# A decoder layer on one core: the last norm, router and gates of the late units in other FFN tiles, the falling exponents on GpSimd, and the first tile's x2 rest last

### Which function is being tuned?

```
x  = layernorm(x + attn(x))        # k, v, r projections of x mixed with its shifted self, a scan over steps, output product
x  = layernorm(x + wkv(w, u, k=x, v=ctx))   # a second scan over steps; w <= 0 decays per step
x  = layernorm(x + ffn(x))
ffn: logits = x @ router.T;  probs = softmax(logits);  top 8 of 32, renormalised -> gate per token and expert
     sum over 32 experts of gate * ((silu(x @ wg) * (x @ wu)) @ wd)          # inner width 96
```

### What does the change do?

Six edits. (1) VectorE's `norm2` of units 2 and 3 goes from `early(17)` to `late(16)`, router part a from tile 19 to 18, part b from 20 to 19; ScalarE's router exponential and TensorE's `route(1)` go from tile 19 to 18; `turn_gates(1)` stays at 21. (2) `rest_x2(3)` goes from 19 to 20. (3) `center_y(2)` and `center_y(3)` stay at tiles 14 and 15 but stand behind that step's `down`, not ahead of it. (4) The falling exponents `fall` were made on VectorE by a scaling and a scan for each channel group; now VectorE scans a ramp 1, 2, 3, ... once at the start, and GpSimd scales it. (5) The first tile's four products with `x2l`, the rest of x2, come last, each `up` with its wait for `x2l` at that place. (6) The wait for `x2l` ahead of the first tile goes.

```diff
@@ names
-        drop = sb("drop", [P, STEPS])
+        ramp = sb("ramp", [P, STEPS])
@@ gpsimd
-            nc.gpsimd.memset(ones[:, :], 1.0).then_inc(s["pads"], 1)
@@ exp_of_w, behind xup
+                pool.wait_ge(s["ramp"], 2)
+                for c in range(CH):
+                    nc.gpsimd.tensor_scalar(fall[:, c, :], ramp[:, :], xwp[:, c:c + 1], 0.0, ALU.mult,
+                                            ALU.add).then_inc(s["fall"], 1)
@@ shift_x1
-                    pool.wait_ge(s["fall"], 2 * CH)
+                    pool.wait_ge(s["fall"], CH)
@@ scalar, beside
-                if n == 19:
+                if n == 18:
                     exp_ln()
                     router_exp(1)
@@ vector
-            def set_fall():
-                dve.wait_ge(s["pads"], 5)
-                dve.wait_ge(s["ew"], 1)
-                for c in range(CH):
-                    nc.vector.tensor_scalar(drop[:, :], ones[:, :], xwp[:, c:c + 1], None,
-                                            ALU.mult).then_inc(s["fall"], 1)
-                    dve.wait_ge(s["fall"], 2 * c + 1)
-                    nc.vector.tensor_tensor_scan(fall[:, c, :], ones[:, :], drop[:, :], 0.0, ALU.mult,
-                                                 ALU.add).then_inc(s["fall"], 1)
-                    dve.wait_ge(s["fall"], 2 * c + 2)
...
+            nc.vector.memset(ones[:, :], 1.0).then_inc(s["ramp"], 1)
+            dve.wait_ge(s["ramp"], 1)
+            nc.vector.tensor_tensor_scan(ramp[:, :], ones[:, :], ones[:, :], 0.0, ALU.mult,
+                                         ALU.add).then_inc(s["ramp"], 1)
             nc.vector.memset(avg[:, :], 1.0 / DIM).then_inc(s["consts"], 1)
...
             mix(0, 1)
-            set_fall()
             diff(1)
@@ vector, early
-                if n == 17:
-                    norm2(2)
-                    norm2(3)
                 if n == 18:
+                    router_a(1)
                     rest_x2(2)
                 if n == 19:
-                    router_a(1)
+                    router_b(1)
+                if n == 20:
                     rest_x2(3)
-                if n == 20:
-                    router_b(1)
@@ vector, late
+                if n == 16:
+                    norm2(2)
+                    norm2(3)
@@ tensor, up
-                parts = [(k, whi, x_) for k in range(CH) for x_ in (x2h, x2l)]
-                parts += [(k, wlo, x2h) for k in range(CH)]
+                if isinstance(n, int) and n == 0:
+                    parts = [(k, w__, x2h) for w__ in (whi, wlo) for k in range(CH)]
+                    parts += [(k, whi, x2l) for k in range(CH)]
+                else:
+                    parts = [(k, whi, x_) for k in range(CH) for x_ in (x2h, x2l)]
+                    parts += [(k, wlo, x2h) for k in range(CH)]
                 for m, (k, part, x_) in enumerate(parts):
                     a = which * DIM + k * P
+                    if isinstance(n, int) and n == 0 and x_ is x2l:
+                        pe.wait_ge(s["x2l"], 2)
@@ tensor, step
                 down(n - 2, j - 2, hf)
+                if between and n in (14, 15):
+                    center_y(n - 12)
                 up(1, n, j, hf)
@@ tensor, between
-                if n == 14:
-                    center_y(2)
                 if n == 15:
                     variance(1, 2)
-                    center_y(3)
                 if n == 16:
                     variance(1, 3)
-                if n == 19:
+                if n == 18:
                     route(1)
                 if n == 21:
                     turn_gates(1)
@@ tensor, ahead of the first tile
             pe.wait_ge(s["x2h"], 2)
-            pe.wait_ge(s["x2l"], 2)
```

More of the change, by code:

```diff
@@ L152, in build @@
         s_wp = [sem(f"wp{i}_in") for i in range(2)]
-        names = """consts pads zeros cen ew fall keepw wo_ps wo dx rmixed silu_r kvmixed k_proj v_proj r_proj
+        names = """consts pads zeros cen ew ramp fall keepw wo_ps wo dx rmixed silu_r kvmixed k_proj v_proj r_proj
             kept_k kept_v kept_r relu_k e2 e1 e1z e2v num1 den1 rden1 wkv y1 o_proj kept_z x1 xs
```

### What does the profiler show before the change?

One profiled execution on the slowest core, in us unless ns is written; L12 is line 12 of the kernel. 1 busy time (PEld: TensorE's weight loads), 2 busy tenths in 40 slices (PEclk: granted clock), 3 DMA queues, 4 the chain that ended last, 5 costly groups with the idle time before them and its releaser, 6 DMA issues.

```text
span 327.3 us, 3884 instructions
## 1 busy us (share of the span) xinstructions
PE 288.4 (88%) x1214; PEld 228.2 (70%) x1214; DVE 213.5 (65%) x339; ACT 174.0 (53%) x286; POOL 119.9 (37%) x103
## 2 busy tenths in 40 slices
PE   2898788989999898878998949999999999999971
PEld 2777566768888675656886638887778788888841
DVE  5999989799824739799529674456536644444443
ACT  1685665463547593843494715444557544444233
POOL 6833240221323565445223424354333544444200
PEclk9999797979999999999999969999999999999997
DMA  6801000104522213131221314733121433333001
GB/s 181 313 0 50 2 1 0 46 2 166 140 91 65 80 48 98 48 96 49 58 89 48 96 51 136 272 96 98 51 93 48 147 97 96 96 92 116 0 3 64
DMA packets 12833, 27.20 MB, mean 83 GB/s; under 512 B 1488, under 2 KB 4176, under 8 KB 12688
## 3 DMA queue, kind: packets, MB, share of 16 engines
q1 hardware_dynamic: 12288, 26.74, 26.0%
q10 hardware_dynamic: 528, 0.24, 0.3%
HBM read 25.80 MB, written 1.18 MB: 82 GB/s over the span
## 4 chain that ended last, share of the span: by engine, by line
PE 57%; DVE 24%; ACT 12%; issue 4%; DMA 1%; POOL 0%; DVEq 0%; ACTq 0%; POOLq 0%; SPq 0%
PE ps L1195 29%; PE ps L1206 15%; PE ps L1110 5%; ACT L472 2%; DVE ps L851 2%; DVE sg L845 2%; PE ps L1146 2%; PE ps L1310 2%; DVE slot L708 2%; ACT hh L477 2%; ACT L480 2%; DVE slot L680 2%; DMA x<-in_xT 1%; DVE slot L756 1%; PE ps L1060 1%
## 5 line engine op out<-in xcount | busy, mean ns | idle before, releaser
L271 POOL TENSOR_TENSOR wlo<-raw,whi 128x768 fp32r<-128x768 f32 x48 | 92.9, 1934 | 163.1 <-ACT whi L468 143.0
L1195 PE MATMUL ps<-x2h,whi 128*128 128x512 f32 x192 | 77.9, 406 | 1.5 <-DVE x2l L737 1.5
L1195 PE MATMUL ps<-x2l,whi 128*128 128x512 f32 x192 | 76.7, 400 | 0.0
L851 DVE TENSOR_TENSOR ps<-ps,sg 128x512 f32<-128x512 f32 x48 | 33.4, 695 | 49.7 <-PE ps L1195 49.5
L477 ACT ACTIVATE hh<-ps 128x512 fp32r<-128x512 f32 x48 | 28.7, 597 | 69.2 <-DVE ps L851 69.2
L1195 PE MATMUL ps<-x2h,wlo 128*128 128x512 f32 x192 | 60.9, 399 | 1.2 <-POOL wlo L271 1.2
L468 ACT ACTIVATE whi<-raw 128x768 fp32r<-128x768 f32 x48 | 40.4, 841 | 32.9 <-PE ps L1206 31.0
L857 DVE TENSOR_TENSOR hl<-ps,hh 128x512 fp32r<-128x512 f32 x48 | 33.0, 688 | 35.0 <-ACT hh L477 34.7
L1206 PE MATMUL ps<-hh,whi 128*128 128x512 f32 x96 | 40.4, 421 | 5.0 <-DVE hl L857 4.9
L1195 PEld LDWEIGHTS ps<-x2h,whi 128*128 128x128 f32 x192 | 36.7, 191 | 10.9 <-issue 2.4
L1195 PEld LDWEIGHTS ps<-x2h,wlo 128*128 128x128 f32 x192 | 36.2, 189 | 10.7 <-POOL wlo L271 2.1
(11 more groups left out here) (150 smaller groups left out, 361.2 us busy)
## 6 DMA issues: line engine op xcount, KB each, us to landing
raw<-in_experts SPq DMA_DIRECT2D x48, 384.0 KB, 3.1
gates<-gate_rows SPq DMA_DIRECT2D x14, 256.0 KB, 4.7
x<-in_xT SPq DMA_DIRECT2D x4, 256.0 KB, 6.0
ctx<-in_ctxT SPq DMA_DIRECT2D x1, 1024.0 KB, 9.7
wp<-in_wproj SPq DMA_DIRECT2D x1, 768.0 KB, 7.5
out<-dx SPq DMA_DIRECT2D x1, 512.0 KB, 4.0
out<-dx SPq DMA_DIRECT2D x2, 256.0 KB, 2.5
wp<-in_wproj SPq DMA_DIRECT2D x1, 256.0 KB, 6.0
```

The lines of the kernel that those rows point to most:

```text
L271: nc.gpsimd.tensor_tensor(wlo[i % SLOTS][:, :], raw[i % 2][:, :], whi[i % SLOTS][:, :].bitcast(f32), ALU.subtract).then_inc(s["w_lo"], 1)
L851: nc.vector.tensor_tensor(ps[:, 5 + 2 * i, :], ps[:, 5 + 2 * i, :], sg[i][:, :], ALU.mult).then_inc(s["h"], 1)
L1195: last = mm(ps[:, 4 + 2 * i + which, :], part[w_][:, a:a + P], x_[:, k, hf * HT:(hf + 1) * HT], start=(m == 0), stop=(m == len(parts) - 1))
```

### What were the times without the change?

| | |
|---|---|
| time, median of 3 runs | 328.14 us (327.59 to 329.48) |
| the profiled execution's own time, and its span | 329.08 us, 327.3 us |
| TensorE busy | 288.4 us, 88% |
| VectorE, ScalarE, GpSimd busy | 65%, 53%, 37% |
| TensorE busy in 126 to 152 us, 165 to 196 us, 196 to 310 us | 21.80 of 26, 23.84 of 31, 114.00 of 114 |
| granted clock in 165 to 196 us, 196 to 310 us | 0.91, 1.00 |
| mean of `hidden` (VectorE L851), `hh` (ScalarE L477), `hl` (VectorE L857) | 695, 597, 688 ns |
| table load of ScalarE (L472, L480) | 1.28 us |
| second half of x, issue to landing (two transfers issued at 2.9 and 3.4 us) | 7.5 and 8.3 us |

### What happened to the run time?

Change in run time: -2.9%.

The changed kernel takes 318.87 us (318.51 to 319.22, four runs) against 328.23 us (four runs of before, 327.59 to 329.48): 9.36 us less, ratio 0.9714 with an interval of 0.969 to 0.9738. The profiled execution took 318.91 us, its span is 317.1 us; against the profiled execution of before that is 10.2 us, because that one lay 0.85 us above the median of its kernel. Executions more than 1.5% above the fastest of their kernel are left out of every ratio; the only ones are three of the thirteen with the first tile's order alone (332.14, 332.56 and 333.11 us).

A forecast was written before the change was run, and what follows sets the result against it. TensorE, busy without a gap from 196 to 310 us, was taken to set the end. Late part 9.1 + 1.4 - 1.8 = 8.7 us plus 1.0 us in front: 328.14 - 9.7 = 318.4 us, range 315.5 to 322.5.

The forecast's parts named there:

- TensorE sets the end from 196 us on: TensorE, busy without a gap from 196 to 310 us, sets the end; any standstill before then is added to the time.
- The waits of 9.1 us for gates, router and `center_y` go: TensorE, 100 to 200 us: waits of 5.7 us for gates, 2.0 for two `center_y`, 1.4 for the router's x2 go.
- A tile more of TensorE's work, about 4.2 us: Ahead of the late transposes: two more `up` products and a `down`, about 4.2 us; the norm's head start covers the remainder.
- About 1.4 us of slow running come back: TensorE after the long gap: the next `down` (2.56 us against 1.39 later) and `up` pair regain about 1.4 us.
- A charge of 1.8 us: At `down(19)`: `hidden(19)` behind router part b makes it wait, partly covered by the transposes; 1.8 us lost with slips elsewhere.
- Late part 8.7 us: Net gain in the late units: 9.1 us of waits plus 1.4 us of slow running minus 1.8 us charged, 8.7 us.
- 0.6 us in front: VectorE at the start: loses 1.6 us of `fall` that ended at 11.74 us; x's second half lands near 11.2, leaving 0.6.
- 0.5 us from the first tile's order: TensorE's first tile: the 1.51 us wait for x2l goes, but first-half gates end at 71.1 us; some 0.5 us is left.
- The predicted rival: Norm and router block VectorE at tiles 16 and 19, `hl` twice late by over 9.1 us; about 331 us, slower chance 0.02.
- the front's share: Gain at the kernel's start: 0.6 us from moving `fall` off VectorE and 0.5 us from the x2l wait, together 1.0 us.

### Why was the prediction right, and which of its terms were off?

The forecast was 318.4 us; the kernel took 318.87 us against 328.23 us before. The main cause is that the late units' gates no longer come late: TensorE stood 5.7 us for the gates and 1.4 us for the router's x2 between tiles 16 and 24, and with the norm moved half a tile up and the router a tile up it stands 0.63 us there, for the rest of tile 19's hidden values. Moving norm and router together, with only the rest of x2 of unit 3 a tile later to make room, took the kernel from 328.97 to 321.01 us, 8.0 us; the whole change gives 9.4 us.

- *TensorE sets the end from 196 us on, so a wait taken away before counts in full.* Right. From the second half of the tokens to the last operation of VectorE it is 117.09 us before and 117.10 us after.
- *The waits of 9.1 us for gates, router and `center_y` go.* Right: all three lines are gone from the list of waits. The reason given was that x2 would stand before the router's products come, though they come a tile earlier. It does, by 0.05 us: x2 ends at 169.35 us and the products start at 169.40 us. So thin a margin was luck: in its old place the norm lost 1.45 us beside GpSimd's `wlo` (last section), in its new one it does not, and the forecast weighed neither. With that loss x2 would have come about 1.4 us late, an estimate from these figures. Each half of that step was needed. With the norm moved alone the kernel took 324.96 us against 328.97 us, and TensorE still stood 3.2 us for the gates; with the router moved alone it took 329.88 us, and TensorE stood 5.5 us for x2.
- *A tile more of TensorE's work, about 4.2 us, lies ahead of the transposes, and the norm's head start covers the remainder of the 5.7 us.* Right in the outcome: the gates end 0.89 us before TensorE comes. But no head start was left at the router's products. What the norm's move gave is a shorter chain behind them: from these products' start to the end of the gates it is 16.31 us before, 16.58 us with the router moved alone, 13.41 us with the norm moved alone and 13.55 us in the whole change, where TensorE needs 14.44 us. With the old 16.31 us it would have stood 1.87 us, an estimate from these figures.
- *About 1.4 us of slow running come back.* Right in kind, too small: the same 133 matmuls between tiles 16 and 24 were busy for 30.51 us at a granted clock of 0.91 before and for 28.48 us at 1.00 after, 2.03 us less. The forecast compared only one `down` and one `up` pair behind the gap and left out the transposes and the rest. The figure is that of one execution of before. In the run with the falling exponents moved alone, whose late part is the same, TensorE ran slow ahead of the gates, where it would have waited anyway: it stood 2.8 us in place of 5.7 us, and the stretch took 35.86 us in place of 37.67 us. Against that execution the late edits would have given 1.81 us less. The Trainium skill, in "TensorE: Matmul & The Clock Gate", under "What's actually happening", says that the clock is held at 1.2 GHz unless recent activity releases it to 2.4 GHz; the trace agrees, with 0.50 after a standstill of 5.5 us in the run with the router moved alone.
- *A charge of 1.8 us, because `hl`, the rest of the hidden values that `down(19)` needs, now stands behind router part b on VectorE, and for slips elsewhere.* The place was right, the sum nearly: `down(19)` waits 0.63 us, and the centering products brought 0.28 us at `down(12)` and 0.75 us at the variance behind them, 1.66 us in all. These two new waits are why the centering edit, with its 2.0 us of waits taken away, gave only 0.99 us.
- *Late part 8.7 us.* The two profiled executions have 8.56 + 0.99 = 9.55 us; the term for the clock makes most of the difference. Without the two edits in front the kernel took 319.89 us against 328.97 us, 9.1 us less. That a sum of waits read from a single execution came this near is partly luck, since the wait for the gates alone was 5.7 us in one execution and 2.8 us in another with the same late part.
- *0.6 us in front, since the second half of x lands near 11.2 us.* Wrong, the one term that failed. The two transfers were issued at 2.9 and 3.4 us and took 7.5 and 8.3 us to land; 11.2 us is the long time on the first issue. With only the falling exponents moved, VectorE stands 1.52 us for the transfer until 11.73 us, which is the long time on the second issue, and starts on it 0.05 us earlier than before. The kernel took 328.82 us against 328.92 us; the times alone would allow 0.6 us (ratio 0.9969 to 1.0011), the trace does not.
- *0.5 us from the first tile's order.* Neither confirmed nor refuted: alone it measured a ratio of 0.9982 (0.9956 to 1.0008), about 0.6 us less, in an interval that includes no difference. That the wait moves from x2l to the first gates was right: 1.51 us became 0.28 us there and 2.08 us at the transposes.
- The predicted rival, norm and router blocking VectorE so that `hl` comes late by more than the 9.1 us, did not come: the `hl` waits from 100 to 200 us went from 3.9 to 4.9 us.

What stays open is the front's share, predicted as 1.0 us. The stretch up to the first centering product of units 2 and 3 took between 75.71 and 78.03 us in five profiled executions in which it holds the same instructions, and 76.37 us in the whole change; the granted clock between 65 and 71 us was 0.57 to 1.00 in those five, and a term of half a microsecond cannot be read through that. Nor do the times settle it: 9.4 us less with the two edits in front and 9.1 us less without them, each known to about 1 us.

### What carries over to other kernels?

A wait at the end of a chain over several in-order engines is taken away by moving every link; find, for each link, when its input stands and when its engine comes to it, since moving one link alone can merely move the wait (with the router alone, from the gates to 5.5 us at the router) or bring a part (with the norm alone, 4.0 of 8.0 us). Put a product that needs no fresh input ahead of one that waits, but look at what the waiting one feeds: half of the gain can return one link later. Do not price a standstill of TensorE by its length alone. The matmuls behind it can run slower too (2.03 us on top of 6.53 us here), and slow work ahead of it can shorten it without any gain: with the same late part TensorE stood 5.7 us in one execution and 2.8 us in another, while the chain that it waited for took 24.10 us in both. Measure the chain, and more than one execution.

### What did the runs show of the hardware that was not expected?

The same operation of the norm on VectorE (L708 before, L711 after, 128x256) took 1.88 us before and 0.43 us after. GpSimd's `wlo` was running beside it before, and not after. The timelines of VectorE and GpSimd before, then after:

```profile
172.52 1.88 DVE L708 SCALAR_TENSOR_TENSOR slot<-slot 128x256 f32<-128x256 f32 x1
```

```profile
172.27 1.85 POOL L271 TENSOR_TENSOR wlo<-raw,whi 128x768 fp32r<-128x768 f32 x1 [5.24 <-ACT whi L468]
```

```profile
166.68 0.43 DVE L711 SCALAR_TENSOR_TENSOR slot<-slot 128x256 f32<-128x256 f32 x1
```

```profile
163.57 1.85 POOL L274 TENSOR_TENSOR wlo<-raw,whi 128x768 fp32r<-128x768 f32 x1 [4.10 <-ACT whi L471]
170.65 1.84 POOL L274 TENSOR_TENSOR wlo<-raw,whi 128x768 fp32r<-128x768 f32 x1 [5.23 <-ACT whi L471]
```

VectorE's operation ended at 174.40 us before, 0.28 us behind the end of `wlo` (174.12 us). The Trainium skill, in "SBUF — State Buffer", under "SBUF: two separate sides", says that a VectorE operation with two SBUF inputs and a GpSimd operation that reads SBUF take one shared port pair for a whole instruction each, and that the other blocks; the rows agree. The three other kernels with the norm in its old place show it again: 1.82 us with the router alone, 1.87 us with the falling exponents alone and with the first tile's order alone, each time ending 0.28 us behind `wlo`. So the new place of the norm also took it out of the way of `wlo`, 1.45 us earlier for x2. The wait of 1.4 us for x2 at the router's products is of that size, so without the collision it would have been near nothing, an estimate from these rows. No run here moves `wlo` alone.

One such collision is still in the chain after the change. The scaling of the exponentials to probabilities, in the late gates, took 1.67 us beside `wlo`; the same operation took 0.29 us in the first half's gates, where it started ahead of `wlo` (68.06 us):

```profile
67.89 0.29 DVE L813 TENSOR_TENSOR probs<-ex,zsum 128x128 f32<-128x128 f32 x1
...
178.96 1.67 DVE L813 TENSOR_TENSOR probs<-ex,zsum 128x128 f32<-128x128 f32 x1
```

```profile
178.62 1.86 POOL L274 TENSOR_TENSOR wlo<-raw,whi 128x768 fp32r<-128x768 f32 x1 [2.36 <-ACT whi L471]
```
